# A reordered head with 40 unread TensorE products, a reordered folding and a reordered last pair

### What does this kernel compute?

```python
mod = (_silu(c) @ wmod).reshape(16, 6, 1, -1)            # sa, ca, ga, sb, cb, gb
h = _layernorm(x) * (1 + ca) + sa
Q, K, V = h @ Wq + bq, h @ Wk + bk, h @ Wv + bv           # per head, 8 heads of 16
qq, kq = Q @ Wc2q + bc2q, K @ Wc2q + bc2q                 # 8 amplitudes per head
fid = (qq @ kq.T) / maximum(norm(qq) * norm(kq), 1e-8)
qw = fid * (1.0 + 0.1 * sin(fid * pi))
aw = 0.5 * qw + 0.5 * (Q @ K.T) / sqrt(16)
attn = concat(softmax(aw) @ V) @ Wo + bo
x1 = _layernorm(h + attn) * g1 + beta1
qm = (x1 @ W1 + b1) @ Wm
qe = tanh(qm) * cos(qm * (pi / 4))
ff = (qe @ Wqo + bqo) @ W2 + b2
x = x + ga * (_layernorm(x1 + ff) * g2 + beta2)
h = _layernorm(x) * (1 + cb) + sb
y = gelu(butterfly(h @ W_exp + b_exp, up) + up_bias)      # 9 stages, 512 wide
x = x + gb * (butterfly(y, down) @ W_con + b_con + down_bias)
```

### What does the change do?

The head's order becomes a table of its own for each engine. Key and value projections, the folded products of weights and their columns go partly or wholly into pair 0's first slot. The small vectors are loaded from ScalarE's queue, and the value weights have a semaphore of their own. For pair 0 the squares and the inverse norms run on VectorE. Entries "w12", "w4" and "w2" issue 40 f32 products of 128x128 into a bank that nothing reads before it is written again. SETUP and FINAL get other slots and orders, and two tables of ScalarE are loaded ahead by a one-column operation in the last pair. W2 is loaded into another buffer.

```diff
-FIRST_STEPS = ("A_stats", "A_norm", "A_h", "A_hb", "A_qk", "A_n2", "A_q", "A_q1", "A_q2", "A_k", "A_k1", "A_k2", "A_v",
-               "A_hk", "A_lk", "A_tk", "A_hq", "A_lq", "A_tq")
+FIRST_ORDER = {
+    "pe": "w12 modulation weights A_h shared w4 biases A_qk w4 A_q turns A_q1 w4 A_q2 w4 A_tk w4 A_tq w2 p0 A_k w4 A_k1 w2",
+    "act": "A_h A_q A_q1 A_q2 A_hk A_hq A_k A_k1",
+    "dve": "A_stats scalars A_qk A_n2 A_lk A_lq A_tk weights A_tq gates",
+    "pool": "A_stats A_norm zeros",
+}
...
 FINAL = {
-    "act": ["A_k1+0 A_k2+0 E1-1", "P_at-1", "T_z-2", "A_hb+0", "", "T_f0-2 T_f1-2", "P_x1-1", "P_sin-1", "P_tanh-1 T_f2-2 P_qe-1 T_f3-2", "", "A_v+0", "", "", "", "", "", "", "E0+0 T_z-1 T_f0-1 E1+0 T_f1-1 T_f2-1 P_at/0 P_at/1 T_f3-1 P_x1/0 P_x1/1 P_sin/0 P_tanh/0 P_sin/1 P_tanh/1 P_qe/0 P_qe/1 T_z/0 T_f0/0 T_z/1 T_f1/0 T_f2/0 T_f0/1 T_f1/1 T_f2/1 T_f3/1 T_f3/0"],
+    "act": ["A_hb+0 E1-1", "P_at-1", "A_k1+0", "T_z-2 A_k2+0", "", "P_x1-1", "P_sin-1 P_tanh-1", "P_qe-1", "T_f0-2 T_f1-2 T_f2-2", "T_f3-2", "A_v+0", "", "", "E0+0", "", "", "", "T_z-1 P_at/0 E1+0 T_f0-1 P_at/1 T_f1-1 T_f2-1 P_x1/0 P_x1/1 P_sin/0 P_sin/1 P_tanh/1 P_tanh/0 P_qe/1 P_qe/0 T_f3-1 T_z/0 T_f0/0 T_z/1 T_f1/0 T_f2/0 T_f3/0 T_f0/1 T_f1/1 T_f2/1 T_f3/1"],
...
 SETUP = {
-    "pe": {(0, 2): "columns", (0, 4): "up0", (0, 5): "up1", (0, 7): "up2", (0, 9): "up3", (0, 10): "up4 up5", (0, 11): "up6", (0, 12): "up7", (1, 4): "dn0", (1, 7): "dn1", (1, 8): "dn2 dn3", (1, 10): "dn4", (1, 12): "dn5 dn6", (1, 15): "dn7"},
+    "pe": {(0, 0): "A_k2 A_v p1 p2 columns", (0, 1): "up0", (0, 4): "up1", (0, 5): "up2", (0, 7): "up3", (0, 8): "up4", (0, 9): "up5", (0, 13): "up6", (1, 0): "up7", (1, 4): "dn0 dn1", (1, 6): "dn2", (1, 7): "dn3", (1, 8): "dn4", (1, 9): "dn5", (1, 12): "dn6", (1, 13): "dn7"},
...
-            load(wv[:, :].rearrange("f (h d) -> f h d", h=H), a["L0_attn_Wv"].rearrange("h f d -> f h d"))
+            load(wv[:, :].rearrange("f (h d) -> f h d", h=H), a["L0_attn_Wv"].rearrange("h f d -> f h d"), "w_v")
...
+            def keep_awake(count):
+
+                if count > 5:
+                    pe.wait_ge(s["w_ident"], 4)
+                for i in range(count):
+                    mm(score[1][:, 512:512 + P], ident[:, :], ident[:, :], start=True, stop=True)
...
+                act.dma_start(vec_rows[at:at + v.shape[0], :], v).then_inc(s["w_first"], 16)
...
                 elif step == "P_x1":
+                    if h == 0:
+                        fn(idle[:, :], zero[:, :], ACT.Silu)
...
                 if step == "T_z":
+                    if h == 0:
+                        fn(idle[:, :], zero[:, :], ACT.Gelu)
...
+            def first_norms():
+
+                dve.wait_ge(s["A_seed"], 3)
+                v.tensor_scalar(halves[:, :], n2c[:, :], -0.5, None, ALU.mult).then_inc(s["A_rn"], 1)
+                for i in range(3):
+                    if i:
+                        dve.wait_ge(s["A_rn"], 4 * i + 1)
+                    v.tensor_tensor(slope[:, :], rn[:, :], rn[:, :], ALU.mult).then_inc(s["A_rn"], 1)
...
+                for side in (1, 0):
+                    v.tensor_tensor(qn[:, side, :, :], qk[:, side, :, :].rearrange("p t (h q) -> p (t h) q", q=NQ),
+                                    rn[:, 32 * side:32 * side + 32].unsqueeze(2).broadcast_to([P, 32, NQ]), ALU.mult)\
+                        .then_inc(s["A_qn"], 1)
...
                     v.tensor_tensor(qk[:, :, :, :], ca_[:, :].rearrange("p (t s c) -> p s t c", t=T, s=2),
...
+                    if first(n):
+                        dve.wait_ge(s["A_qk1"], 1)
+                        v.tensor_tensor(sq[:, :, :, :], qk[:, :, :, :], qk[:, :, :, :], ALU.mult).then_inc(s["A_qk2"], 1)
```

More of the change, by code:

```diff
@@ L86 @@
 FINAL = {
[4 rows of a table removed]
[4 rows of a table added]
 }
 SETUP = {
[4 rows of a table removed]
[4 rows of a table added]
 }
 SEMS = """
-w_mod w_first w_rest w_zero w_ident w_mask ones_ready
+w_mod w_v w_first w_rest w_zero w_ident w_mask ones_ready
 x_in modA_in modP_in xp_in rows_in ks_in qs_in kfpad_in stored
@@ L285, in build @@
         w1T = o_F[:, 1, :]
-        w2 = sines[:, 1, 0:512]
+        w2 = g_F[:, 0, :]
         b_blocks = at_F[0:CH, 0:P]
@@ L319, in build @@
         block = ctx.enter_context(nc.Block())
-        FIRST_LOADS, REST_LOADS, FOLD_LOADS = 14, 11, 7
+        FIRST_LOADS, REST_LOADS, FOLD_LOADS = 13, 11, 7
         FIRST = 0
@@ L425, in _ @@
                 load(w[:, :].rearrange("f (h d) -> f h d", h=H), a[name].rearrange("h f d -> f h d"))
[L426 to L435, removed]
+            load(wc2q[:, :], a["L0_attn_Wc2q"].rearrange("h d q -> (h d) q"))
             load(wo[:, :], a["L0_attn_Wo"])
-            load(wc2q[:, :], a["L0_attn_Wc2q"].rearrange("h d q -> (h d) q"))
             load(bc2q_row, a["L0_attn_bc2q"].rearrange("h q -> (h q)").partition_broadcast(P))
-            load(wv[:, :].rearrange("f (h d) -> f h d", h=H), a["L0_attn_Wv"].rearrange("h f d -> f h d"))
+            load(wv[:, :].rearrange("f (h d) -> f h d", h=H), a["L0_attn_Wv"].rearrange("h f d -> f h d"), "w_v")
             for j, name in enumerate(("L0_attn_g2", "L0_attn_beta2", "L0_ffn_b_con", "L0_ffn_down_bias")):
@@ L574, in transposes, with modulation @@
                 return last
-            def first_products():
+            def modulation():
                 pe.wait_ge(s["w_ident"], 4)
@@ L589, in first_products, with weight_transposes @@
                 last.then_inc(s["pr_mm"], 1)
+            def weight_transposes():
                 pe.wait_ge(s["w_first"], 16 * FIRST_LOADS)
@@ L592, in first_products, with shared_products, bias_products @@
                 nc.tensor.transpose(av[:, 0:14], vec_rows, ident[0:14, 0:14]).then_inc(s["pr_mm"], 1)
[L593 to L596, removed]
+            def shared_products():
                 pe.wait_ge(s["pr_ev"], 5)
+                mm(score[0][:, 0:64], wqT, blk, start=True, stop=True)
+                mm(score[0][:, 64:128], wkT, blk, start=True, stop=True).then_inc(s["pr_mm"], 1)
+            def bias_products():
                 pe.wait_ge(s["pr_silu"], 2)
[L599 to L603, removed]
+                mm(score[0][:, 512:576], bcasts, blk, start=True, stop=True)
+                mm(score[0][:, 576:640], bcast1, blk, start=True, stop=True)
+                mm(score[0][:, 640:641], wo[:, :], cols[:, BV:BV + 1], start=True, stop=True)
+                nc.tensor.transpose(av[:, BQ_D:BK_D + 1], vec_d, ident[0:2, 0:2]).then_inc(s["pr_mm"], 1)
             def rest_transposes():
@@ L611, in rest_transposes, with rest_product @@
                 last.then_inc(s["pr_mm"], 1)
[L612 to L618, removed]
-                pe.wait_ge(s["pr_ev"], 8)
+            def rest_product(i):
+                pe.wait_ge(s["pr_ev"], 8)
+                if i == 0:
+                    for c in range(CH):
+                        mm(av[:, 0:NQ], w1T[:, P * c:P * c + P], wm[:, c, :], start=c == 0, stop=c == CH - 1)
+                    return
+                if i == 1:
+                    for c in range(CH):
+                        last = mm(av[:, NQ:2 * NQ], b1_cols[:, c, :], wm[:, c, :], start=c == 0, stop=c == CH - 1)
+                    last.then_inc(s["pr_mm"], 1)
+                    return
+                pe.wait_ge(s["pr_ev"], 9)
                 for c in range(CH):
@@ L641, in fold_columns @@
                 last.then_inc(s["f_cols"], 1)
-                pe.wait_ge(s["pr_ev"], 9)
+                pe.wait_ge(s["pr_ev"], 10)
                 for c in range(CH):
@@ L709, in chain_a @@
                     pe.wait_ge(s["q_ready"], 3 * n + 3)
+                    pe.wait_ge(s["qf_ready"], n + 1)
                     mm(ca_[:, :], wk_d[:, :], h_F[q][:, :], start=True, stop=True).then_inc(s["A_kmm"], 1)
@@ L717, in chain_a @@
                     pe.wait_ge(s["k_ready"], 3 * n + 3)
+                    if first(n):
+                        pe.wait_ge(s["w_v"], 16)
                     for t in range(T):
@@ L723, in chain_a @@
                     if first(n):
-                        pe.wait_ge(s["v_ready"], 1)
+                        pe.wait_ge(s["q_ready"], 3)
                     if not side:
@@ L740, in chain_p @@
                     b = step == "P_o1"
+                    if first(n) and not b:
+                        pe.wait_ge(s["pr_done"], 1)
                     pe.wait_ge(s["o_ready"], PB * n + b + 1)
@@ L888, in heads @@
                     pe.wait_ge(s["v_ready"], n + 1)
-                    if not first(n):
+                    if first(n):
+                        pe.wait_ge(s["pr_ev"], 10)
+                    else:
                         pe.wait_ge(s["f_z"], BLOCK_STAGES + 1)
@@ L924, in body @@
                     for step in setup("pe", n, k):
-                        if step == "columns":
+                        if step[0] == "A":
+                            chain_a(step, FIRST, 0)
+                        elif step[0] == "p":
```

(84 more changed lines are left out.)

### What did one profiled run look like?

How to read it: one execution, slowest core, us unless ns; L and a number is a source line. 1 busy time by engine, 2 the same in 40 slices (tenths; PEclk the granted TensorE clock), 3 DMA queues, 4 the chain that set the end, 5 groups by cost and what they waited for, 6 DMA issues and landing times.

```text
span 465.1 us, 7705 instructions
## 1 busy us (share of the span) xinstructions
PE 352.3 (76%) x2429; PEld 239.6 (52%) x2429; DVE 297.4 (64%) x642; ACT 299.1 (64%) x399; POOL 236.7 (51%) x634
## 2 busy tenths in 40 slices
PE   2866857887688879878986997798879778576453
PEld 2634635656465566646563746474556455335233
DVE  2332678667766777778876868676877675816442
ACT  4231343584669887878888878887987798454240
POOL 7242494357658653875487367537752622432120
PEclk9998578999899879988998889798978998979569
DMA  4402961098107643791649264727443780110000
GB/s 86 123 1 53 120 125 24 1 133 141 24 1 91 78 60 99 84 107 36 138 62 111 71 96 55 94 92 90 64 51 92 91 104 10 40 29 25 1 1 27
DMA packets 45008, 31.77 MB, mean 68 GB/s; under 512 B 11504, under 2 KB 43531, under 8 KB 44972
## 3 DMA queue, kind: packets, MB, share of 16 engines
q1 hardware_dynamic: 44972, 31.34, 43.9%
HBM read 10.29 MB, written 2.13 MB: 27 GB/s over the span
## 4 chain that ended last, share of the span: by engine, by line
PE 39%; POOL 19%; DVE 16%; ACT 12%; issue 10%; SPq 2%; DMA 1%; POOLq 0%; DVEq 0%; ACTq 0%
PE chainX L798 6%; PE score L873 5%; DVE prob L1469 3%; ACT sines L1089 3%; PE av L895 3%; PE chainP L782 3%; DVE prob L1465 3%; POOL var L1582 3%; PE av L813 2%; DVE stat L1259 2%; PE chainP L781 2%; ACT k_parts L1011 1%; SPq L411 1%; PE chainA L710 1%; POOL z L1592 1%
## 5 line engine op out<-in xcount | busy, mean ns | idle before, releaser
L1465 DVE SCALAR_TENSOR_TENSOR prob<-sines,score 128x1024 f32<-128x1024 f32 x64 | 77.3, 1217 | 31.8 <-ACT sines L1089 31.7
L1089 ACT ACTIVATE sines<-score 128x1024 f32<-128x1024 f32 x64 | 65.4, 1024 | 27.2 <-PE score L854 27.1
L1092 ACT ACTIVATE prob<-prob 128x1024 f32<-128x1024 f32 x64 | 66.6, 1049 | 21.8 <-DVE prob L1469 21.6
L1469 DVE SCALAR_TENSOR_TENSOR prob<-score,prob 128x1024 f32<-128x1024 f32 x64 | 75.5, 1214 | 7.1 <-PE score L873 6.8
L873 PE MATMUL score<-qs,ks 128*128 128x256 bf16 x256 | 45.2, 314 | 11.1 <-DVE prob L1469 5.6
L854 PE MATMUL score<-qf,kfpad 128*128 128x256 f16 x256 | 41.3, 289 | 13.4 <-DVE prob L1465 10.4
L873 PEld LDWEIGHTS score<-qs,ks 128*128 128x128 bf16 x256 | 25.7, 109 | 32.2 <-DVE prob L1465 11.3
L854 PEld LDWEIGHTS score<-qf,kfpad 128*128 128x128 f16 x256 | 25.4, 105 | 30.5 <-DVE prob L1465 17.3
L895 PE MATMUL av<-prob,v_T 128*32 128x256 f32 x512 | 34.4, 408 | 0.7 <-ACT wdn L1096 0.7
L1572 POOL TENSOR_TENSOR agg<-stat 128x4 f32<-128x4 f32 x21 | 4.3, 204 | 59.5 <-DVE stat L1259 59.5
L1005 ACT ACTIVATE q_parts<-chainA,cols 128x512 bf16<-128x512 f32 x24 | 16.3, 679 | 23.2 <-PE chainA L702 15.1
(11 more groups left out here) (322 smaller groups left out, 870.0 us busy)
## 6 DMA issues: line engine op xcount, KB each, us to landing
qs<-q_parts SPq DMA_DIRECT2D x64, 128.0 KB, 5.1
ks<-k_parts SPq DMA_DIRECT2D x64, 128.0 KB, 5.5
rows<-gate_rows SPq DMA_DIRECT2D x8, 512.0 KB, 3.9
x_a<-in_L_attn_x SPq DMA_DIRECT2D x8, 256.0 KB, 6.4
kfpad<-kf SPq DMA_DIRECT2D x32, 64.0 KB, 2.5
x_p<-in_L_attn_x SPq DMA_DIRECT2D x8, 256.0 KB, 6.1
out<-o_T SPq DMA_DIRECT2D x7, 256.0 KB, 2.4
prob<-in_L_wmod SPq DMA_DIRECT2D x1, 384.0 KB, 4.1
```

The lines of the kernel that those rows point to most:

```text
L1089: fn(sines[:, m % 2, :], score[m % 2][:, :], ACT.Sin, scale=SIN_SCALE).then_inc(s["sin_done"], 1)
L1092: fn(prob[:, m, :], prob[:, m, :], ACT.Exp, scale=0.05).then_inc(s["exp_done"], 1)
L1465: v.scalar_tensor_tensor(prob[:, m, :], sines[:, m % 2, :], 10.0, score[m % 2][:, :], ALU.add, ALU.mult).then_inc(s["tile_read"], 1)
L1469: v.scalar_tensor_tensor(prob[:, m, :], score[m % 2][:, :], 2.5, prob[:, m, :], ALU.mult, ALU.add).then_inc(s["tile_read"], 1)
```

### How fast was the old version?

| what | value |
|---|---|
| median of 3 runs | 470.24 us (468.2 to 470.45) |
| profiled execution: its own time, its span | 466.88 us, 465.1 us |
| busy share of the span: TensorE, its weight loads, VectorE, ScalarE, GpSimd | 76%, 52%, 64%, 64%, 51% |
| mean granted TensorE clock | 0.884 |
| chain that ended last, by engine | PE 39%, POOL 19%, DVE 16%, ACT 12%, issue 10% |

### What was predicted before the run?

The prediction took the first 45 us as bound by latency, one chain with no engine full. From 470.2 us it took 19 off for the head, added 3 for the first pair and took 3 off for the tail: about 451 us, range 442 to 460.

### Did it help?

The kernel now needs 5.1% less time.

| | before | changed |
|---|---|---|
| median | 470.35 us | 445.25 us |
| all its runs | 468.2 to 470.51 us | 443.51 to 446.42 us |
| ratio, 95% interval | | 0.9485 [0.9439, 0.9531] |
| profiled execution: time, span | 466.88, 465.1 us | 443.51, 440.6 us |
| mean granted clock of TensorE | 0.884 | 0.872 |

Measured a second time, together with the later experiments, the changed kernel took 442.2 us, ratio 0.9396 [0.936, 0.9433]. The two intervals do not meet, so a part measured in one set of runs is not read to better than about 1% against the other set.

A forecast was written before the change was run, and what follows sets the result against it.

The forecast's parts named there:

- 19 us less in the head: Head, up to the first pair's cosines: they start near 26 us instead of 44.84, 19 us earlier.
- 3 us more in the first pair: First pair: work moved out of the head, about 7 us of TensorE there, is charged 3 us beside the folding.
- 3 us less in the tail: Tail: two of four 1.28 us table loads around sine and tanh go, gelu's is done ahead; 3 us saved.
- the feature products end near 12.5 us: Head: products for the cosine features end near 12.5 us instead of 19.31.
- The norms and the split: Head, behind the feature products: these steps add 7 us, with key transposes starting near 20.5 us.
- from the key transposes to the first cosines: End of the head: the same 5.9 us of copy and transfer as before, so cosines start near 26 us.
- the weights' transfer would no longer decide: Start of the head: TensorE's wait for weights, the last landing at 11.66 us before, no longer sets the time.
- Unread products as a way to halve the head's products: Head: products should halve, as the same eight value products took 2.08 us there and 1.17 us later.
- The charge itself: First pair: value projection, last key piece and folded products moved in, charged at 3 us.
- The table loads: Tail: two of four 1.28 us loads around sine and tanh go, gelu's is done ahead; 3 us.
- The way to the other side: Head and first pair: low clock doubles head products, pair stretches by the 19 us gained, 472 us; chance of slower 0.03.

### Why the prediction came out right, and where its terms were wrong

The main cause of the measured gain of 25.1 us (470.35 to 445.25 us) is the order of the work in three separate stretches: the head (10.5 us less up to the first sine, some 3 us of it from the norms' move to VectorE), the slots of the folding (5.7 us less in the first pair) and the last pair (8.6 us less to the end). Undoing parts showed it. With both the folding's slots and the last pair undone, so that only the head was new, the kernel took 460.83 us, against 442.2 us for the full change and 471.99 us for the kernel before, measured beside it. In an earlier set, beside 471.55 us for the kernel before, it took 453.34 us with the old slots of the folding alone and 449.76 us with the old last pair alone. How the head's gain divides among its own edits was read from traces and not tested. The 40 unread products are not the main cause: without them the kernel took 445.87 us, a difference that is not clear of noise.

The prediction was 451 us in a range of 442 to 460, from three terms: 19 us less in the head, 3 us more in the first pair, 3 us less in the tail. The direction and the range held, but all three terms were off. That the sum came out near was luck: the head gave 8.5 us less than forecast and the first pair 8.7 us more, which cancel, and the 5.6 us by which the tail was underrated is about what the measured time lies below 451.

**The head, predicted 19 us, measured 10.5.** The step that failed is "the feature products end near 12.5 us"; they ended at 19.5, as late as before. The norms and the split after that were about right: forecast at 7 us, though the sum sets the key transposes 8 us behind the feature products (20.5 and 12.5 us), and they began 8.0 us behind them (19.7 before). Of these 11.7 us less, 2.8 came with the norms on VectorE, 5.9 because ScalarE no longer made the key and value pieces ahead of the split, and 3.0 because TensorE no longer ran the folded products ahead of the transposes. Three things were not in the sum. The first 12 unread products took 5.5 us, 0.23 us a row where later ones took 0.13, and held the modulation back until 7.9 us (6.3 without them). Two small VectorE operations waited behind GpSimd's memset, 2.47 us instead of 0.47. And the four feature products (eight rows) were not halved: they took 2.02 us, about as before (2.06), not the 1.17 us that such products take later. With the memset moved out of the way alone, in one execution, they took 1.10 us and ended at 14.2 us, and the first sine came at 30.1 us instead of 35.4: 5.3 of the missing 8.5 us. Another 1.4 us were lost at the end of the head: from the key transposes to the first cosines it took 7.3 us, not the 5.9 of before, with unread products, a folded product and the key projection between them in TensorE's program. That the weights' transfer would no longer decide was right.

**Unread products as a way to halve the head's products.** They do for some: folded, key and value products behind them took about half as long (value products 1.16 us against 2.07 without) and the key transposes 0.63 us against 1.01, but the feature products did not change (2.02 us with and without). And in an in-order program they stand in front of the work that they speed up. 11.4 us of the chain of the first 35 us were theirs, and the first sine came at 35.4 us with them and at 35.5 without. What they may give behind it, some 2 us in the first pair, the times do not resolve.

**The first pair, predicted 3 us longer, measured 5.7 shorter.** The step that failed charged the work moved into the pair and took the folding's new slots as worth nothing. The charge itself was not far off: with the old slots and everything else new the pair took 53.0 us, 1.4 more than before. With the new slots it took 45.9. The old slots put the folding's last products (3.84 us) ahead of the pair's last slots; the new ones put them behind the first slot of the second pair, and VectorE goes from 7.38 to 10.00 us busy in the ten microseconds from 65 us on.

**The tail, predicted 3 us, measured 8.6.** The table loads were the named term. With the loads ahead kept and the old order put back, the last stretch took 94.9 us in one kernel and 92.3 in another, against 95.9 before and 87.3 with the full change: the loads gave 1 to 4 us, so the 3 us were about right for them, and the order 4 to 8. The step that failed is that the reordered table was not costed at all. It moves the seventh pair's last feed-forward products behind the last pair's residual steps, which come 8.8 us earlier.

**The way to the other side**, low clock in the head and a first pair stretched by all that was gained, did not happen. The granted clock did read 0.50 in the head, from 14 to 21 us, but the feature products under it took what they took before (2.02 us against 2.06), and the first pair grew shorter.

### What carries over to other kernels?

Cost each table of a reordering by its own stretch: mark where a stage opens in both traces and subtract; a total that comes out right can hide terms that are wrong by 9 us each way. In programs that run in order, work issued to keep an engine awake costs its own length wherever the engine would not have waited that long, so compare its share of the chain with what the later products save. Before shortening a chain of small operations, look at what other engines run beside it: one memset held two operations of the chain up for 2 us, and moved to a later place it held up one that was not on the chain.

### What did the runs show of the hardware?

- A GpSimd memset of 128x4096 f16 (3.5 us) held two VectorE operations of 128x128 f32 with constant and per-partition scalars until it ended: 2.47 us against 0.47. The Trainium skill, "SBUF — State Buffer", section "Who interferes with whom", says that VectorE and GpSimd share a pair of ports, that such an operation can need it, and that whoever comes first holds it for the whole instruction; the trace agrees, the pair of operations ending 0.14 us behind the memset. Where the memset ran later, another such operation of 16x256 took 3.02 us instead of 0.28 and ended 0.14 us behind it too, while two-operand operations issued just before it, during the memset, took their usual 0.41 and 0.27 us.
- Five executions with that memset in the head show the granted clock at 0.50 to 0.55 from 14 to 21 us, in the first of them after TensorE had waited 2.6 us for VectorE; the one without the wait shows 1.00 there and the low level of 0.50 at 34 to 40 us. Why the level falls at these places was not tried.
- The granted clock's column is no sure sign of the speed in the head: without the unread products it read 1.00 from 14 to 40 us, and the feature products still took 2.02 us and the value products at 37 us 2.07; before, it read 1.00 and the feature products took 2.06. The length of a known product tells more. The Trainium skill, "TensorE: Matmul & The Clock Gate", section "Part 1: The HAM clock gate (the "warmup" mystery)", calls the throttled state the default, which activity releases; the lengths in the head agree (the modulation's first products took 1.86 us without the unread products ahead of them and 1.04 with them), the column, which read 1.00 in both, does not.
- One table load ahead, by a one-column Silu, served the two sines and two tanhs behind it without another load; before, four loads of 1.28 us stood around them.
